# A transformer block on eight cores: Q projection interleaved with layer norm, and the O transposes of attention reordered

## Chip, cores and metric

The kernel runs on all 8 cores of one Trainium2 chip; each core handles 4 of the 32 sequences and does the same work, with no exchange between cores. The metric is the device time in microseconds of the slowest core; lower is better.

## The reference

For each sequence of 2048 tokens with 1024 features: a layer norm, causal attention of 16 heads of 64, and a gated feed-forward part whose operands are rounded to 4-bit floats in blocks of 16. Both read the same normalized input, and both are added to x.

```python
xn = _layernorm(x, axis=-1)
# attention
q = (xn @ Wq).reshape(Bb, Tt, H, hs).transpose(0, 2, 1, 3)
k = (xn @ Wk).reshape(Bb, Tt, H, hs).transpose(0, 2, 1, 3)
v = (xn @ Wv).reshape(Bb, Tt, H, hs).transpose(0, 2, 1, 3)
scores = jnp.einsum('bhqd,bhkd->bhqk', q, k) / np.sqrt(hs)
attn = softmax(where(causal, scores, -inf))
o = jnp.einsum('bhqk,bhkd->bhqd', attn, v)
o = jnp.swapaxes(o.reshape(Bb, Tt, H * hs), 1, 2).reshape(Bb, Tt, H * hs)
# feed-forward, fp4_linear rounds both operands
h = silu(fp4_linear(xn, w_gate)) * fp4_linear(xn, w_up)
x = x + o @ Wp + fp4_linear(h, w_down)
```

## The kernel before

A first part rounds and transposes the three feed-forward weights once. Then a loop runs over the 4 sequences (`bi`, called batches here), with five stages, each a block of its own: every engine gets a program of its own, and a block ends when all have ended. The order on each engine is written out by hand, and engines wait for each other on counters.

**Stage A** (from L278) goes over 16 tiles `st` of 128 tokens. VectorE takes the statistics (`bn_stats`, L340 to L346); ScalarE makes `rstd` with Ln and Exp (L314, L316); VectorE normalizes (L350) and rounds the tile to 4 bits (`quant`, 17 operations); ScalarE casts the unrounded tile (L322); TensorE transposes both versions into `ptA` (L368, L371); ScalarE copies them to `xnTZ` and `xqb` (L327, L331). SP stores `xqb`, and only then issues the next load of x but one tile behind (L299, L303). ScalarE's program goes tile by tile: Ln, Exp, cast, two copies.

**Stage B** (from L379) projects. POOL waits for all stores of stage A (L391), then loads Wq into `wbuf`; Wk and Wv follow into the same buffer when the last product of the matrix before is done. TensorE makes 32 products of Q, 32 of K and 32 of V, each of 8 matmuls of 512 columns, in two banks of `pq`. ScalarE evicts Q and K (L443), VectorE V (L457).

**Stage C** (from L474) is attention. TensorE's list is `order`, VectorE's is `dvor`. For each head `h` and chunk `c` of 512 queries there are c + 1 sets of scores `("sc", h, c, g)` of 4 matmuls (L568) into one tile `ps` of four banks; ScalarE takes the exp of each set (L616), and the next set waits for it. VectorE multiplies the last set of a chunk by the causal mask (`msk`, L632). `("av", h, c)` multiplies by V with 4c + 4 matmuls (L586) into one of two banks of `pav` and waits for the mask. VectorE copies the result (`avev`, L644) to `OTs`. Then `("tp", h, qt)`, 16 per head, transposes 128 queries of it into one of two banks of `ptC` (L601), and VectorE divides by the softmax sum (`oev`: a reciprocal, L654, and a multiplication, L656). Transpose `qt` waits for `oev` of `qt` − 2. The transposes of head h − 1 are spread over head h:

```python
order: sc(h,0,0) av(h-1,3) sc(h,1,0) av(h,0) sc(h,1,1) tp(h-1,0..3)
       sc(h,2,0) av(h,1) sc(h,2,1) tp(h-1,4..7) sc(h,2,2) tp(h-1,8..11)
       sc(h,3,0) av(h,2) sc(h,3,1) tp(h-1,12..15) sc(h,3,2) sc(h,3,3)
dvor:  avev(h-1,3) msk(h,0) oev(h-1,0..3) avev(h,0) msk(h,1) oev(h-1,4..7)
       avev(h,1) msk(h,2) oev(h-1,8..11) avev(h,2) oev(h-1,12..15) msk(h,3)
```

Head 0 has no transposes inside; those of head 15 stand at the end. The fourth stage multiplies by Wp, the fifth is the feed-forward part; the change doesn't touch them.

Of the kernel before, what the change touches and what calls it, by code (L numbers as in the profile page):

```python
# [7 lines left out]
F32 = mybir.dt.float32  # L8
BF16 = mybir.dt.bfloat16
# [5 lines left out]
T = 2048  # L15
# [91 lines left out]
def build_program():  # L107
# [159 lines left out]
    for bi in range(NBATCH):  # L267
        with nc.sbuf_tensor(f"xnTZ{bi}", [128, KD * T], BF16) as xnTZ, \
# [4 lines left out]
            with nc.sbuf_tensor(f"xt{bi}", [128, 2 * D], F32) as xt2, \  # L273
                 nc.sbuf_tensor(f"xn{bi}", [128, D], F32) as xnt, \
                 nc.sbuf_tensor(f"xnb{bi}", [128, D], BF16) as xnb, \
                 nc.sbuf_tensor(f"xqb{bi}", [128, D], BF16) as xqb, \
                 nc.psum_tensor(f"ptA{bi}", [128, 2048], BF16) as ptA, \
                 nc.Block() as b:  # L278
                sdvA, sacA, speA = sdv.v, sac.v, spe.v
                a0 = [axl.s[0].v, axl.s[1].v]  # L280
                as0 = ascr.s[0].v
                a_ld = lambda st: a0[st % 2] + 16 * (st // 2 + 1)
                a_i1 = lambda st: sdvA + 3 * st + 1
                a_ixn = lambda st: sdvA + 3 * st + 2
                a_i2 = lambda st: sdvA + 3 * st + 3
                a_rst = lambda st: sacA + 3 * st + 1
                a_xnb = lambda st: sacA + 3 * st + 2
                a_ev = lambda st: sacA + 3 * st + 3
                a_tp = lambda st: speA + st + 1
# [17 lines left out]

                @b.scalar
                def _(s):
                    for st in range(NT):  # L310
                        s.wait_ge(sdv.h, a_i1(st))
                        if st >= 1:
                            s.wait_ge(sdv.h, a_ixn(st - 1))
                        s.activation(rstd[:], bnag[:, 1:2], AF.Ln)  # L314
                        s.drain()
                        s.activation(rstd[:], rstd[:], AF.Exp, scale=-0.5  # L316
                                     ).then_inc(sac.h, 1)
                        s.drain()
                        s.wait_ge(sdv.h, a_ixn(st))
                        if st >= 1:  # L320
                            s.wait_ge(spe.h, a_tp(st - 1))
                        s.copy(xnb[:], xnt[:]).then_inc(sac.h, 1)  # L322
                        s.drain()
                        s.wait_ge(spe.h, a_tp(st))
                        if st >= 1:
                            s.wait_ge(ascr.s[0].h, as0 + 16 * st)
                        s.copy(  # L327
                            ap(xnTZ, st * 128, [[KD * T, 128], [T, KD], [1, 128]]),
                            ptA[:, 0:1024])
                        s.drain()  # L330
                        s.copy(xqb[:], ptA[:, 1024:2048]).then_inc(sac.h, 1)  # L331
                        s.drain()
                sac.v += 3 * NT

                @b.vector
                def _(v):
                    for st in range(NT):
# [20 lines left out]
                sdv.v += 3 * NT  # L358

                @b.tensor  # L360
                def _(t):
                    for st in range(NT):
                        t.wait_ge(sdv.h, a_i2(st))
                        t.wait_ge(sac.h, a_xnb(st))
                        if st >= 1:
                            t.wait_ge(sac.h, a_ev(st - 1))
                        for kc in range(KD):
                            t.transpose(ptA[:, kc * 128:(kc + 1) * 128],  # L368
                                        xnb[:, kc * 128:(kc + 1) * 128], ident[:])
                        for kc in range(KD):  # L370
                            ins = t.transpose(  # L371
                                ptA[:, 1024 + kc * 128:1024 + (kc + 1) * 128],
                                xqb[:, kc * 128:(kc + 1) * 128], ident[:])
                        ins.then_inc(spe.h, 1)
                spe.v += NT

            with nc.psum_tensor(f"pq{bi}", [128, 1024], F32) as pq, \
                 nc.sbuf_tensor(f"wbuf{bi}", [128, KD * D], BF16) as wbuf, \
                 nc.Block() as b:  # L379
                speB, sdvB, sacB = spe.v, sdv.v, sac.v  # L380
                bw0 = bwl.s[0].v
                asB = ascr.s[0].v
                b_wld = lambda wi: bw0 + 16 * (wi + 1)
                b_mm = lambda gi: speB + gi + 1
                b_eva = lambda gi: sacB + gi + 1
                b_evv = lambda gi: sdvB + gi - 64 + 1
                b_last = {0: b_mm(31), 1: b_mm(63), 2: b_mm(95)}

                @b.gpsimd
                def _(g):  # L390
                    g.wait_ge(ascr.s[0].h, asB)  # L391
                    for wi, wsrc in enumerate((Wq_d, Wk_d, Wv_d)):
                        if wi > 0:
                            g.wait_ge(spe.h, b_last[wi - 1])
                        bwl.issue(g.dma_start(
                            ap(wbuf, 0, [[KD * D, 128], [D, KD], [1, D]]),
                            ap(wsrc.tensor, 0, [[D, 128], [128 * D, KD], [1, D]])))

                @b.tensor
                def _(t):  # L400
                    gi = 0
                    for wi in range(2):
                        t.wait_ge(bwl.s[0].h, b_wld(wi))
                        for oc in range(KD):
                            for tc in range(4):
                                if gi >= 2:
                                    t.wait_ge(sac.h, b_eva(gi - 2))
                                bank = (gi % 2) * 512
                                for kc in range(KD):
                                    ins = t.matmul(  # L410
                                        pq[:, bank:bank + 512],
                                        wbuf[:, kc * D + oc * 128:kc * D + (oc + 1) * 128],
                                        xnTZ[:, kc * T + tc * 512:kc * T + (tc + 1) * 512],
                                        start=(kc == 0), stop=(kc == KD - 1))
                                ins.then_inc(spe.h, 1)
                                gi += 1
                    t.wait_ge(bwl.s[0].h, b_wld(2))
                    for st in range(NT):
                        for nc2 in range(2):
                            if gi in (64, 65):  # L420
                                t.wait_ge(sac.h, b_eva(gi - 2))
                            else:
                                t.wait_ge(sdv.h, b_evv(gi - 2))
                            bank = (gi % 2) * 512
                            for kc in range(KD):
# [6 lines left out]
                            gi += 1  # L432
                spe.v += 96

                @b.scalar
# [32 lines left out]
            with nc.sbuf_tensor(f"expT{bi}", [128, 28 * 512], BF16) as expT, \  # L468
# [543 lines left out]
```

## Time and profile before

| what | us |
|---|---|
| median of 2 runs | 12,311.57 (12,285.46 to 12,337.68) |
| profiled execution, its own time | 12,357.88 |
| its span, slowest of 8 cores | 12,356.4 (others from 12,230.2) |
| busy: TensorE matmul, VectorE, ScalarE | 5,578.7, 6,737.4, 2,092.4 |
| batch 0: stage A to the first product of Q | 1280 to 1804.7 |
| batch 0: products of Q, K and V | 1804.7 to 2035 |
| batch 0: attention | 2035 to 2833 |
| batch 0: product with Wp, then feed-forward | 2833 to 2953, then to 4059 |

The four batches look alike. No engine is busy all the time, so a stage's length is read from the chain of waits inside it, not from shares of busy time. A row of the timeline has the start, the duration, the engine, the line, the operation and its operands, how many instructions are merged, and in brackets how long the engine sat idle before and what ended that. A matmul's duration includes its way through the array, so starts of neighbours lie closer than durations say.

### The profile page before, as it was taken

Reading aid. Unit: us, or ns where it says so; the run is one execution under the profiler, and the core shown is the slowest. Engines: PE = TensorE matmul, PEld = TensorE weight load, DVE = VectorE, ACT = ScalarE, POOL = GpSimd, SP = SyncE. Lnnn points to the kernel's source line nnn. Section 1 sums busy time; section 2 is a strip of 40 time slices with the busy share of each in tenths; the row PEclk is TensorE's granted clock in tenths of the full one; section 3 lists DMA queues with packets and bytes.
Section 4 is the critical chain, followed back from the end, with each engine's and each line's share of the span. In section 5 each row is a group of like instructions: output and inputs, shape, how many; then the busy total and the mean of one; then the engine's idle time right before and its main releaser. Section 6 shows DMA issues by size and latency. Waiting matters only on the chain. (4 is left out here: it accounts for less than half of the span.)

```text
span 12356.4 us, 76550 instructions; the slowest of 8 cores (12230.2 to 12356.4 us)
## 1 busy us (share of the span) xinstructions
PE 5578.7 (45%) x21884; PEld 2342.2 (19%) x22160; DVE 6737.4 (55%) x8066; ACT 2092.4 (17%) x2071; POOL 15.5 (0%) x22
## 2 busy tenths in 40 slices
PE   0000027664555027664555027664555027665555
PEld 0000012222222012222222012222222012222222
DVE  8889541234777641334777641234777642234777
ACT  0000112330101112330101112330101112330100
POOL 0000000000000000000000000000000000000000
PEclk9999997666777557666777557666777557667777
DMA  0110110003000010003000010003000010003000
GB/s 31 44 49 26 41 26 16 12 11 104 24 30 29 26 26 17 12 11 104 28 26 29 26 26 17 11 12 103 30 24 29 26 26 17 12 13 106 24 30 26
DMA packets 378824, 394.51 MB, mean 32 GB/s; under 512 B 273712, under 2 KB 273712, under 8 KB 377392
## 3 DMA queue, kind: packets, MB, share of 16 engines
q1 hardware_dynamic: 361776, 356.04, 9.5%
q0 software_dynamic: 16640, 33.56, 1.6%
q8 instruction: 192, 3.15, 0.1%
q14 instruction: 216, 1.77, 0.0%
HBM read 305.14 MB, written 117.96 MB: 34 GB/s over the span
## 5 line engine op out<-in xcount | busy, mean ns | idle before, releaser
L858 PE MATMUL pg<-wgE,xqld 128*128 128x512 bf16 (+1 forms) x2948 | 848.7, 439 | 1945.5 <-DVE hh L963 1699.6
L616 ACT ACTIVATE expT<-ps 128x2048 bf16<-128x2048 f32 x640 | 1201.3, 1877 | 1818.2 <-PE ps L568 1815.8
L568 PE MATMUL ps<-QT,KT 64*128 64x512 bf16 x2560 | 930.0, 499 | 384.7 <-ACT expT L616 374.1
L586 PE MATMUL pav<-expT,Vb 128*65 128x512 bf16 x2560 | 928.5, 534 | 237.5 <-DVE expT L632 237.5
L368 PE MATMUL ptA<-ident,xnb 128*128 128x128 bf16 x512 | 64.8, 307 | 1914.5 <-DVEq L357 1914.5
L963 DVE TENSOR_TENSOR hh<-hh,pu 128x512 f32<-128x512 f32 (+1 forms) x384 | 247.0, 643 | 1106.4 <-ACT hh L915 1060.3
L915 ACT ACTIVATE hh<-pg 128x512 f32<-128x512 f32 (+1 forms) x384 | 215.8, 562 | 3536.6 <-PE pu L864 3524.9
L891 PE MATMUL pdn<-wdE,hqT 128*128 128x512 bf16 x2752 | 763.5, 444 | 75.8 <-ACT hqT L924 65.5
L858 PEld LDWEIGHTS pg<-wgE,xqld 128*128 128x128 bf16 x3072 | 340.4, 114 | 2384.4 <-issue 2212.0
L864 PE MATMUL pu<-wuE,xqld 128*128 128x512 bf16 (+1 forms) x3072 | 781.7, 405 | 0.0
L632 DVE TENSOR_TENSOR expT<-expT,mstrip 128x2048 bf16<-128x2048 bf16 x256 | 313.7, 1225 | 643.3 <-ACT expT L616 622.9
L644 DVE CAST OT<-pav 65x512 bf16<-65x512 f32 x256 | 175.7, 686 | 793.8 <-PE pav L586 765.1
L259 PE MATMUL ptW<-ident,wqt 128*128 128x128 bf16 x528 | 65.8, 306 | 1193.3 <-DVEq L225 1188.9
L410 PE MATMUL pq<-xnTZ,wbuf 128*128 128x512 bf16 x2004 | 522.6, 429 | 147.9 <-DMA wbuf<-Wq 83.1
L457 DVE CAST Vb<-pq 128x512 bf16<-128x512 f32 x128 | 88.7, 693 | 884.1 <-PE pq L426 884.1
L654 DVE RECIPROCAL rcp<-ptC 128x1 f32<-128x1 bf16 x1024 | 171.9, 168 | 669.7 <-PE ptC L601 536.1
L586 PEld LDWEIGHTS pav<-expT,Vb 128*65 128x65 bf16 x2560 | 366.8, 153 | 822.7 <-issue 757.9
L368 PEld LDWEIGHTS ptA<-ident,xnb 128*128 128x128 bf16 x512 | 49.6, 139 | 1930.4 <-issue 1930.4
L864 PEld LDWEIGHTS pu<-wuE,xqld 128*128 128x128 bf16 x3072 | 337.6, 110 | 403.3 <-issue 189.0
L891 PEld LDWEIGHTS pdn<-wdE,hqT 128*128 128x128 bf16 x2816 | 306.8, 111 | 512.8 <-issue 313.7
L568 PEld LDWEIGHTS ps<-QT,KT 64*128 64x128 bf16 x2560 | 232.3, 109 | 892.4 <-issue 810.0
L601 PE MATMUL ptC<-ident,OT 65*128 65x65 bf16 x1024 | 173.1, 211 | 505.6 <-DVE Osb L656 501.2
(72 smaller groups left out, 7823.2 us busy)
## 6 DMA issues: line engine op xcount, KB each, us to landing
xt<-x SPq DMA_DIRECT2D x64, 512.0 KB, 4.1
y_scr<-ysb SPq DMA_DIRECT2D x128, 256.0 KB, 2.1
xtE<-x SPq DMA_DIRECT2D x64, 512.0 KB, 6.7
ytE<-y_scr SPq DMA_DIRECT2D x64, 512.0 KB, 6.0
out<-outE SPq DMA_DIRECT2D x64, 512.0 KB, 3.8
wgE<-wgq_t SPq DMA_DIRECT2D x4, 5632.0 KB, 20.9
wuE<-wuq_t SPq DMA_DIRECT2D x4, 5632.0 KB, 38.3
wdE<-wdq_t SPq DMA_DIRECT2D x4, 5632.0 KB, 54.7
```

What stands on the lines that cost most here:

```text
L410: ins = t.matmul(pq[:, bank:bank + 512], wbuf[:, kc * D + oc * 128:kc * D + (oc + 1) * 128], xnTZ[:, kc * T + tc * 512:kc * T + (tc + 1) * ...
L568: ins = t.matmul(ps[:, i * 512:(i + 1) * 512], KTb[hb:hb + 64, ho * T + kt * 128:ho * T + (kt + 1) * 128], QTb[hb:hb + 64, ho * T + c * 51 ...
L586: ins = t.matmul(pav[0:65, bank:bank + 512], Vb[:, (h * NT + kt) * 65:(h * NT + kt) * 65 + 65], expT[:, kp * 512:(kp + 1) * 512], start=(k ...
L601: ins = t.transpose(ptC[:, (qt % 2) * 1024:(qt % 2) * 1024 + 65], OTs[0:65, qt * 128:(qt + 1) * 128], ident[0:65, 0:65])
L616: s.activation(expT[:, ecol:ecol + 2048], ps[:], AF.Exp, scale=0.125).then_inc(sac.h, 1)
L632: v.tensor_tensor(expT[:, mcol:mcol + 2048], expT[:, mcol:mcol + 2048], ap(mstrip, 384, [[896, 128], [-128, 4], [1, 512]]), ALU.mult).then ...
L644: v.tensor_copy(OTs[0:65, c * 512:(c + 1) * 512], pav[0:65, bank:bank + 512]).then_inc(sdv.h, 1)
L858: t.matmul(pg[:, bank:bank + icw], xqld[:, (st % 2) * D + kc * 128:(st % 2) * D + (kc + 1) * 128], wgE[:, kc * I + io:kc * I + io + icw], ...
L864: ins = t.matmul(pu[:, bank:bank + icw], xqld[:, (st % 2) * D + kc * 128:(st % 2) * D + (kc + 1) * 128], wuE[:, kc * I + io:kc * I + io + ...
L891: ins = t.matmul(pdn[:, bank:bank + 512], hqT[:, kc2 * 128:(kc2 + 1) * 128], wdE[:, kc2 * D + nc2 * 512:kc2 * D + (nc2 + 1) * 512], start= ...
L915: s.activation(hhh[:, coff:coff + icw], pg[:, bank:bank + icw], AF.Silu).then_inc(sac.h, 1)
L963: v.tensor_tensor(hhh[:, coff:coff + icw], hhh[:, coff:coff + icw], pu[:, bank:bank + icw], ALU.mult).then_inc(sdv.h, 1)
```

## The change

Stages A and B become one block. POOL waits for the transfers of the batch before, then loads Wq at once; Wk and Wv are loaded as before. TensorE's program becomes one list: after every fourth tile of stage A it makes the 8 products of Q for those 512 tokens. ScalarE's list has their 8 evictions at the same place, between the copies of that tile and Ln of the next. K and V follow behind the last tile, K with its loops the other way round.

In attention, the four groups of transposes move to directly behind av(h−1,3), av(h,0), av(h,1) and av(h,2), and VectorE's list follows: each group of `oev` stands directly behind its `avev`, ahead of the mask. The wait of `avev` for the transposes of the head before is deleted. The core of the diff:

```diff
+                peo = []
+                for st in range(NT):
+                    peo.append(("tpA", st, 0))
+                    if st % 4 == 3:
+                        peo += [("q", oc, st // 4) for oc in range(KD)]
+                peo += [("k", oc, tc) for tc in range(4) for oc in range(KD)]
+                peo += [("v", st, nc2) for st in range(NT) for nc2 in range(2)]
...
+                aco = []
+                for st in range(NT):
+                    aco += [("rst", st, 0), ("xnb", st, 0), ("aev", st, 0)]
+                    if st % 4 == 3:
+                        aco += [("qe", oc, st // 4) for oc in range(KD)]
+                aco += [("ke", oc, tc) for tc in range(4) for oc in range(KD)]
...
+                @b.gpsimd
+                def _(g):
+                    for hh_, vv_ in fence_vals:
+                        g.wait_ge(hh_, vv_)
+                    for wi, wsrc in enumerate((Wq_d, Wk_d, Wv_d)):
+                        if wi == 1:
+                            g.wait_ge(spe.h, b_q(KD - 1, 3))
+                        elif wi == 2:
+                            g.wait_ge(spe.h, b_k(KD - 1, 3))
...
                     order.append(("sc", h, 0, 0))
                     if h >= 1:
                         order.append(("av", h - 1, 3))
+                        order += [("tp", h - 1, qt) for qt in range(0, 4)]
                     order.append(("sc", h, 1, 0))
                     order.append(("av", h, 0))
+                    if h >= 1:
+                        order += [("tp", h - 1, qt) for qt in range(4, 8)]
                     order.append(("sc", h, 1, 1))
-                    if h >= 1:
-                        order += [("tp", h - 1, qt) for qt in range(0, 4)]
                     order.append(("sc", h, 2, 0))
                     order.append(("av", h, 1))
-                    order.append(("sc", h, 2, 1))
-                    if h >= 1:
-                        order += [("tp", h - 1, qt) for qt in range(4, 8)]
-                    order.append(("sc", h, 2, 2))
                     if h >= 1:
                         order += [("tp", h - 1, qt) for qt in range(8, 12)]
+                    order.append(("sc", h, 2, 1))
+                    order.append(("sc", h, 2, 2))
                     order.append(("sc", h, 3, 0))
                     order.append(("av", h, 2))
-                    order.append(("sc", h, 3, 1))
                     if h >= 1:
                         order += [("tp", h - 1, qt) for qt in range(12, 16)]
+                    order.append(("sc", h, 3, 1))
...
                     if h >= 1:
                         dvor.append(("avev", h - 1, 3))
+                        dvor += [("oev", h - 1, qt) for qt in range(0, 4)]
                     dvor.append(("msk", h, 0))
-                    if h >= 1:
-                        dvor += [("oev", h - 1, qt) for qt in range(0, 4)]
                     dvor.append(("avev", h, 0))
-                    dvor.append(("msk", h, 1))
                     if h >= 1:
                         dvor += [("oev", h - 1, qt) for qt in range(4, 8)]
+                    dvor.append(("msk", h, 1))
                     dvor.append(("avev", h, 1))
-                    dvor.append(("msk", h, 2))
                     if h >= 1:
                         dvor += [("oev", h - 1, qt) for qt in range(8, 12)]
+                    dvor.append(("msk", h, 2))
...
                             v.wait_ge(spe.h, c_av(h, c))
-                            if h >= 1:
-                                v.wait_ge(spe.h, c_tp(h - 1, 4 * c + 3))
```

## Rows read from the trace of the kernel before

**Rows 1.** Waits: engine, line, awaited one: us in total, times, longest.

```profile
ACT expT L616 <- PE ps L568: 1815.8, 635, 6.0
...
PE pq L410 <- DMA wbuf<-Wq: 83.1, 4, 23.2
```

**Rows 2.** Timeline of ScalarE, end of tile 2 and start of tile 3, batch 0.

```profile
1372.88 1.01 ACT L331 COPY xqb<-ptA 128x1024 bf16<-128x1024 bf16 x1
1380.87 0.20 ACT L314 ACTIVATE rstd<-bnag 128x1 f32<-128x1 f32 x1 [6.98 <-DVE bnag L346]
```

**Rows 3.** Windows, Q products: stretch, us, PE busy, PEld busy, clock, DMA, GB/s.

```profile
1804.70:1870.80 66.10, 65.34 (x250) 27.22 (x254) 0.86 0.00 1
4581.70:4651.00 69.30, 68.61 (x250) 28.09 (x254) 0.79 0.00 1
7358.60:7427.20 68.60, 67.70 (x250) 27.78 (x254) 0.80 0.00 1
10133.80:10191.20 57.40, 56.60 (x250) 25.15 (x254) 0.97 0.00 1
```

**Rows 4.** The same view, start of the first Q run.

```profile
1804.70:1808.20 3.50, 3.49 (x9) 1.25 (x9) 1.00 0.00 0
1808.20:1822.00 13.80, 13.64 (x63) 6.08 (x63) 1.00 0.01 1
```

**Rows 5.** Timeline of ScalarE in attention: one head of batch 0.

```profile
2316.62 1.88 ACT L616 ACTIVATE expT<-ps 128x2048 bf16<-128x2048 f32 x1 [2.10 <-PE ps L568]
2323.05 1.88 ACT L616 ACTIVATE expT<-ps 128x2048 bf16<-128x2048 f32 x1 [4.55 <-PE ps L568]
2326.58 1.88 ACT L616 ACTIVATE expT<-ps 128x2048 bf16<-128x2048 f32 x1 [1.65 <-PE ps L568]
...
2337.25 1.88 ACT L616 ACTIVATE expT<-ps 128x2048 bf16<-128x2048 f32 x1 [5.65 <-PE ps L568]
...
2348.02 1.88 ACT L616 ACTIVATE expT<-ps 128x2048 bf16<-128x2048 f32 x1 [4.92 <-PE ps L568]
2353.25 1.88 ACT L616 ACTIVATE expT<-ps 128x2048 bf16<-128x2048 f32 x1 [3.35 <-PE ps L568]
...
2364.35 1.88 ACT L616 ACTIVATE expT<-ps 128x2048 bf16<-128x2048 f32 x1 [2.10 <-PE ps L568]
```

**Rows 6.** Timeline of TensorE, the same head.

```profile
2316.45 5.53 PE L586 MATMUL pav<-expT,Vb 128*65 128x512 bf16 x16
...
2324.49 1.02 PE L586 MATMUL pav<-expT,Vb 128*65 128x512 bf16 x4 [1.54 <-DVE expT L632]
...
2331.74 3.60 PE L586 MATMUL pav<-expT,Vb 128*65 128x512 bf16 x8 [2.12 <-DVE expT L632]
...
2345.24 0.22 PE L601 MATMUL ptC<-ident,OT 65*128 65x65 bf16 x1 [3.88 <-DVE Osb L656]
2345.89 0.22 PE L601 MATMUL ptC<-ident,OT 65*128 65x65 bf16 x1 [0.44 <-DVE Osb L656]
2346.04 1.89 PE L568 MATMUL ps<-QT,KT 64*128 64x512 bf16 x4
2347.85 4.33 PE L586 MATMUL pav<-expT,Vb 128*65 128x512 bf16 x12
2352.12 1.03 PE L568 MATMUL ps<-QT,KT 64*128 64x512 bf16 x4
```

**Rows 7.** Timeline of VectorE, the same head.

```profile
2322.16 0.69 DVE L644 CAST OT<-pav 65x512 bf16<-65x512 f32 x1 [5.96 <-PE pav L586]
2323.01 1.23 DVE L632 TENSOR_TENSOR expT<-expT,mstrip 128x2048 bf16<-128x2048 bf16 x1 [0.16 <-issue]
...
2346.80 0.25 DVE L656 TENSOR_SCALAR Osb<-ptC,rcp 128x64 bf16<-128x64 bf16 x1
```

**Rows 8.** Timeline of TensorE at the end of batch 0's attention: transposes of head 15.

```profile
2800.75 0.32 PE L601 MATMUL ptC<-ident,OT 65*128 65x65 bf16 x2 [1.12 <-DVE OT L644]
...
2802.34 0.19 PE L601 MATMUL ptC<-ident,OT 65*128 65x65 bf16 x1 [0.47 <-DVE Osb L656]
```

More of the change, by code:

```diff
@@ L285, in build_program, with pq_prev_done @@
                 a_i2 = lambda st: sdvA + 3 * st + 3
[L286 to L289, printed above, removed]
+                b_ve = lambda gi: sdvA + 48 + gi + 1
+                def pq_prev_done(t, gbi):
+                    if gbi < 2:
+                        return
+                    j = gbi - 2
+                    if j < 32:
+                        t.wait_ge(sac.h, b_qe(j % 8, j // 8))
+                    elif j < 64:
+                        j -= 32
+                        t.wait_ge(sac.h, b_ke(j % 8, j // 8))
+                    else:
+                        t.wait_ge(sdv.h, b_ve(j - 64))
                 fence_vals = [(s.h, s.v) for d in ALL_DS for s in d.s]
@@ L306, in _ @@
                             ap(xqb, 0, [[D, 128], [128, KD], [1, 128]])))
+                @b.gpsimd
[7 more added lines that the diff above has]
+                            g.wait_ge(spe.h, b_k(KD - 1, 3))
+                        bwl.issue(g.dma_start(
+                            ap(wbuf, 0, [[KD * D, 128], [D, KD], [1, D]]),
+                            ap(wsrc.tensor, 0, [[D, 128], [128 * D, KD], [1, D]])))
@@ L308, in _ @@
                 @b.scalar
                 def _(s):
[L310 to L332, printed above, removed]
@@ L335, in _ @@
                 @b.vector
                 def _(v):
+                    v.wait_ge(axl.s[0].h, a0[0])
                     for st in range(NT):
@@ L357, in _ @@
                         v.nop().then_inc(sdv.h, 1)
-                sdv.v += 3 * NT
+                    for st in range(NT):
+                        for nc2 in range(2):
+                            gi = 64 + st * 2 + nc2
+                            v.wait_ge(spe.h, b_v(st, nc2))
+                            bank = (gi % 2) * 512
+                            v.tensor_copy(
+                                ap(Vb, ((nc2 * 8) * NT + st) * 65,
+                                   [[H * NT * 65, 128], [NT * 65, 8], [1, 64]]),
+                                pq[:, bank:bank + 512]).then_inc(sdv.h, 1)
+                            v.drain()
@@ L360, in _ @@
+                    v.memset(ap(Vb, 64, [[H * NT * 65, 128], [NT * 65, H],
+                                         [65, NT], [1, 1]]), 1.0)
+                    v.drain()
                 @b.tensor
                 def _(t):
[L362 to L423, printed above, removed]
@@ L431, in _ @@
                             ins.then_inc(spe.h, 1)
[L432 to L466 removed]
+                spe.v += NT + 96
+                sac.v += 3 * NT + 64
+                sdv.v += 3 * NT + 32
             with nc.sbuf_tensor(f"expT{bi}", [128, 28 * 512], BF16) as expT, \
```

147 lines of the change are left out of this document (116 added, 31 removed).

## The prediction, made before the changed kernel had run

> **What bounds the kernel now.** I read the waits first, then the timeline of each engine across the places the change touches, then the matmul windows of the Q projection. The waits [rows 1] say where the two edited stages lose time: ScalarE waits 1815.8 us in attention for TensorE's scores, and TensorE waits 83.1 us, four times, for Wq. In attention the chain is exp, scores, exp: there is one score tile of four banks, so a set of scores waits for the exp before it, and the exp waits for all four matmuls. What else TensorE does between two sets shows as the distance between two exps. One head, first exp to the same exp of the next head, is 2364.35 − 2316.62 = 47.73 us [rows 5], ten distances: 6.43, 3.53, 3.14, 7.53, 3.98, 6.79, 5.23, 3.14, 3.98, 3.98 (an exp of 1.88 plus the idle time before the next; the third, fifth, eighth and ninth are read from the gaps between the rows shown). The other heads of the trace repeat this, mean 47.78. A plain score step is 3.14 where TensorE runs at 2.4 GHz and 3.98 at 1.2 GHz.
>
> Before attention, stage A is paced by VectorE, and each tile starts with a pause: ScalarE ends the tile's last copy and gets the next rstd operand 6.98 us later [rows 2]. Then Q, K, V run on TensorE alone.
>
> **Stage A and Q: what goes.** The load of Wq moves to the head of stage A on POOL's queue, 0.5 ms before it is needed. The 83.1 us of waits [rows 1] shrink to what the last tile's two ScalarE copies take, 2 × 1.01 [rows 2] and some latency, 2.4 each: −73.5. Wk and Wv are issued on POOL behind the same events as before and stay exposed.
>
> Three of four chunks of Q (64 matmuls each) move into stage A. The four Q runs of now last 66.1, 69.3, 68.6 and 57.4, sum 261 [rows 3]. A chunk alone: its start is slow, 9 matmuls in 3.5, then 63 take 13.8, 0.219 each [rows 4], so 3.5 + 55 × 0.219 = 15.5; at the pace of the runs whose mean clock is 0.79 or 0.80 [rows 3], (69.3 − 3.5) / 247 = 0.266 each behind the start, 18.1, say 18.0. I take the middle, 16.8. Behind stage A one chunk per batch is left, 4 × 16.8 = 67: −194.
>
> **What it adds there.** ScalarE works its list in order: after the two copies of tile 3 come eight evictions of Q, and only then Ln and Exp of tile 4. VectorE does the statistics of tile 4 and then waits for that rstd; its eighteen remaining operations, and through them TensorE's transposes and the next x load, wait behind it. So a chunk hides only in the 6.98 us [rows 2] which now cover the x load and the statistics: 16.8, plus at most one ScalarE copy (1.01) and 0.1 of latency, minus 6.98, is 10.9 late; twelve times: +131. SP's queue is not touched: its stores wait for the copies, which stand ahead of the evictions. Tile 0's x load now lands beside Wq's transfer; x is issued first, I take 2 us per batch, +8, with bounds of nothing and the 18 us that Wq is waited for now. The block boundary that goes lay inside the Wq wait. Sum for A and Q: −73.5 − 194 + 131 + 8 = −128. With chunks of 18.0 it is −73.5 − 189 + 145 + 8 = −109; with chunks of 15.5 and an undisturbed x load −73.5 − 199 + 115 = −157. These are its ends; an x load held up by the whole 18 adds 65 more.
>
> A rule on the pace of the chunks: the rows have 0.79 and 0.80 as mean clock for batches 2 and 3, 0.97 for batch 4 [rows 3]. The Trainium skill (TensorE: Matmul & The Clock Gate, Part 1) states a current limit that takes a die to 13/16 of the clock once three of its cores run dense matmuls, as long as they do. The trace agrees for the middle batches, not for the last. By it every chunk runs at the slower end above; by the row of batch 4, at the faster one.
>
> **Attention: the new order.** Now the four groups of O transposes each stand behind a set of scores, under the exp of those scores. They move right behind the AV products, and VectorE's list moves with them, masks last. Nothing is added or removed; the deleted wait was implied by VectorE's own order. But the third transpose of a group needs the first one's eviction (two ptC banks), and that eviction now stands behind the copy of the AV result just produced. So AV, copy, evictions, transposes and scores become one serial chain:
>
> - After AV(h−1,3): 1.12 to the first transpose, 1.59 to the fourth [rows 8], 0.15 to the scores [rows 6]: 2.86.
> - After AV 0, 1, 2: copy 0.18 later (2321.98 to 2322.16) [rows 6, 7], 0.69 long, a gap of 0.16 [rows 7], one eviction step of 0.65, another 0.65, 0.15 [rows 6]: 2.48.
> - Mask 0 waits for four evictions: fourth transpose to the end of its eviction 1.16 (2345.89 to 2347.05), a gap of 0.2, mask 1.23, 0.25 to the AV [rows 6, 7].
>
> What is gained: AV 1 no longer waits 2.12 for its mask, and the stall of 3.88 behind mask 2 goes [rows 6].
>
> The clock must be chosen. A run of matmuls after pauses starts slow: of the sixteen AV matmuls of 5.53 us nine went at 0.427 and seven at 0.216, behind four slow scores; the Q run was slow for nine matmuls in all [rows 4, 6]. Those are my ends for an unbroken run, scores included: 4 or 9 slow AV matmuls; I take 6.5, which gives AV 3 5.00, AV 1 3.28 and AV 2 4.12, against 5.53, 3.60 and 4.33 [rows 6]. Scores right after such a run and its chain I take fast (exp 1.13 after their start), as those at 2352.12; AV 0, after two pauses, slow, four matmuls 1.86, and plain steps slow: 2.12 of pause was enough for the slow 3.60 [rows 5, 6].
>
> The ten distances, first AV 0.17 before the first exp [rows 5, 6]:
>
> 1. −0.17 + 5.00 + 2.86 + 1.13 = 8.82.
> 2. AV 0 starts at −0.17 + 5.00 + 1.12 + 1.59 + 1.16 + 0.2 + 1.23 + 0.25 = 10.38; + 1.86 + 2.48 + 1.98 (slow scores to exp, 2346.04 to 2348.02) = 16.70: 7.88.
> 3. 3.98.
> 4. −0.17 + 3.28 + 2.48 + 1.13 = 6.72.
> 5. and 6. 3.98 each.
> 7. −0.17 + 4.12 + 2.48 + 1.13 = 7.56.
> 8. to 10. 3.98 each.
>
> The sum is 54.86 against 47.73: +7.13. Head 0 of a batch has no transposes and the tail is unchanged, so 15 heads of 4 batches: 60 × 7.13 = +428. Bounds: 4 slow matmuls in each run, 53.3, +332; 9 slow ones (all 8 of AV 1) and both fast sets of scores slow, 57.9, +613.
>
> **Sum.** +428 − 128 = +300. The profiled execution took 12,357.9 (span 12,356.4, 1.5 around it); it is 46 above the median of the runs, so the 12,658 of that execution answer to 12,311.6 + 300 = 12,612 by the median: I predict 12,610. With all bounds: +332 − 157 = +175 to +613 − 109 + 65 = +569.
>
> **Rivals.**
>
> - *TensorE stays fast in attention.* If the transposes next to the AV runs keep the clock at 2.4 GHz all head, the same walk gives 45.2 per head (7.84, 6.16, 3.14, 5.77, 3.14, 3.14, 6.63 and three of 3.14: AV matmuls at 0.216, and AV 1 and 2 wait half a microsecond for their masks): −155 − 128 = −283, 12,030, faster. Against it: the clock is at its lower level after pauses of 2.12 now, and the new chains leave pauses of 2.5 to 2.9. It decides once a head is under 49.9, where attention pays back A's 128. Chance 0.04.
> - *Half of that:* the clock falls later than I assume, a head of 50 to 52.5, net 0 to +160: about 12,400. Chance 0.12.
> - *The slow end:* scores after the chains are slow and long runs turn fast late, net +400 to +569: about 12,800. For it: four transposes over 2.5 us are little work. Chance 0.11.
> - *Q hides wholly in stage A:* if ScalarE's evictions did not hold back rstd, the 131 go: +169, 12,480. Against it: the list puts rstd behind them. The Trainium skill (same page, Architectural detail, engine queue depths) calls ScalarE's queue strictly first in, first out; by it this can't be, and the trace shows nothing on ScalarE out of its list's order. Chance 0.05.
>
> **How the numbers follow.** The forecast (net +175 to +400) has 0.68: own range 12,490 to 12,710. The range 12,470 to 12,740 leaves out the first rival, most of the second and most of the slow end, about 0.2. A measurement of this kernel can tell about 2%, 246 us, from no change, that is 12,558. Of the forecast's 0.68, 0.53 lies above it; with the slow end, slower 0.64. Same: 0.15 + 0.12 + 0.05 = 0.32. Faster 0.04.
>
> **What would show it.** Per head: about 54.9 us between like exps, the distances 1, 2 and 7 longer by some 2.4, 4.3 and 2.3, the sixth down from 6.79 to 3.98; VectorE copies ahead of every group of evictions. Stage A: TensorE's wait for Wq gone, and ScalarE's Ln of tiles 4, 8 and 12 some 18 us after the copy ahead of the evictions, not 7. Wrong it would be if a head is under 52, or if Ln of those tiles isn't late.

## The result, and the profile after

The changed kernel takes 12,682.9 us (median of 9 runs, 12,648.5 to 12,737.5) against 12,285.3 (8 runs): a ratio of 1.032, interval 1.030 to 1.034. It is slower, as forecast; the number forecast was 12,610 and the range 12,470 to 12,740. Its profiled execution took 12,682.86 us, span 12,681.3. That of before took 12,357.9, which is 73 above the median of its eight runs, so the two profiled executions lie only 325 apart. The forecast was added to the median of two runs, 12,311.6; on the median of eight the same +300 would have been 12,585, and the change measured is +398.

Cut at three points that every core's trace has (start of stage A's statistics, first and last exp of attention), mean of the eight cores, summed over the four batches, in us:

| kernel | A, Q, K, V to the first exp | attention | behind it | one head |
|---|---|---|---|---|
| before | 2915.8 | 3013.6 | 5078.6 | 47.77 |
| after | 2772.2 | 3519.5 | 5068.6 | 56.17 |
| difference | −144 | +506 | −10 | +8.40 |
| forecast | −128 | +428 | 0 | +7.13 |

"One head" is the mean distance between like exps, heads 1 to 15. Sixty heads of 8.40 are 504: the loss is all there. The differences sum to 352 and not to the 398 between the medians, because the profiled execution of before was above its own median. Attention hardly depends on the core (3012 to 3017 before, 3514 to 3527 after); the first column does, with the clock granted to Q, K and V: 2876 to 2961 before and 2753 to 2806 after, and the four cores with the highest clock of either kernel (0 to 3 before, 4 to 7 after) differ by 131 and not by 144.

The waits of after (engine, line, awaited one: us in total, times, longest) say the same. This row answers to the first of [rows 1]: 1815.8 became 2325.1, longer by 509.

```profile
ACT expT L659 <- PE ps L611: 2325.1, 636, 9.2
```

The wait of TensorE for Wq, 83.1 us in [rows 1], is gone.

**Stage A.** The timeline of ScalarE around tile 3 of batch 0 (start, us, engine, line, operation, in brackets the idle time before and what ended it), first the end of tile 2, as in [rows 2]:

```profile
1372.61 1.01 ACT L387 COPY xqb<-ptA 128x1024 bf16<-128x1024 bf16 x1
1380.40 0.20 ACT L366 ACTIVATE rstd<-bnag 128x1 f32<-128x1 f32 x1 [6.78 <-DVE bnag L420]
...
1403.67 1.01 ACT L387 COPY xqb<-ptA 128x1024 bf16<-128x1024 bf16 x1
...
1421.28 0.59 ACT L394 CAST QT<-pq 128x512 bf16<-128x512 f32 x1 [1.14 <-PE pq L473]
1422.05 0.20 ACT L366 ACTIVATE rstd<-bnag 128x1 f32<-128x1 f32 x1 [0.19 <-issue]
```

Behind tile 2, Ln starts 7.79 us after the start of the last copy; behind tile 3 it starts 18.38 after it, straight behind the eighth eviction and waiting for nothing else. The Q chunk itself, on TensorE:

```profile
1404.83 16.36 PE L473 MATMUL pq<-xnTZ,wbuf 128*128 128x512 bf16 x64 [2.38 <-ACT xqb L387]
```

In the mean over all cores and batches, it is 41.1 to 41.4 us from the statistics of tiles 4, 8 and 12 to those of the next tile, against 31.3 to 31.4 at the same tiles of before: 9.9 late, twelve times, +119.

**Attention.** ScalarE's exps, two heads of batch 0, in the view of [rows 5]; the head of 2261.67 lasts 55.74 us, that of 2317.41 lasts 56.75:

```profile
2261.67 1.88 ACT L659 ACTIVATE expT<-ps 128x2048 bf16<-128x2048 f32 x1 [2.38 <-PE ps L611]
2272.19 1.88 ACT L659 ACTIVATE expT<-ps 128x2048 bf16<-128x2048 f32 x1 [8.64 <-PE ps L611]
...
2317.41 1.88 ACT L659 ACTIVATE expT<-ps 128x2048 bf16<-128x2048 f32 x1 [2.10 <-PE ps L611]
2326.64 1.88 ACT L659 ACTIVATE expT<-ps 128x2048 bf16<-128x2048 f32 x1 [7.35 <-PE ps L611]
2334.65 1.88 ACT L659 ACTIVATE expT<-ps 128x2048 bf16<-128x2048 f32 x1 [6.14 <-PE ps L611]
...
2345.59 1.88 ACT L659 ACTIVATE expT<-ps 128x2048 bf16<-128x2048 f32 x1 [5.08 <-PE ps L611]
...
2362.22 1.88 ACT L659 ACTIVATE expT<-ps 128x2048 bf16<-128x2048 f32 x1 [6.79 <-PE ps L611]
...
2374.16 1.88 ACT L659 ACTIVATE expT<-ps 128x2048 bf16<-128x2048 f32 x1 [2.10 <-PE ps L611]
```

TensorE over the same stretch, the view of [rows 6]:

```profile
2261.22 6.20 PE L629 MATMUL pav<-expT,Vb 128*65 128x512 bf16 x16
...
2270.21 1.89 PE L611 MATMUL ps<-QT,KT 64*128 64x512 bf16 x4
2272.86 1.89 PE L629 MATMUL pav<-expT,Vb 128*65 128x512 bf16 x4 [0.77 <-DVE expT L675]
...
2297.88 4.08 PE L629 MATMUL pav<-expT,Vb 128*65 128x512 bf16 x12
...
2317.24 5.50 PE L629 MATMUL pav<-expT,Vb 128*65 128x512 bf16 x16
2323.80 0.32 PE L644 MATMUL ptC<-ident,OT 65*128 65x65 bf16 x2 [1.05 <-DVE OT L685]
2324.73 0.19 PE L644 MATMUL ptC<-ident,OT 65*128 65x65 bf16 x1 [0.62 <-DVE Osb L697]
2325.39 0.19 PE L644 MATMUL ptC<-ident,OT 65*128 65x65 bf16 x1 [0.46 <-DVE Osb L697]
2325.51 1.03 PE L611 MATMUL ps<-QT,KT 64*128 64x512 bf16 x4
2328.38 1.89 PE L629 MATMUL pav<-expT,Vb 128*65 128x512 bf16 x4 [1.84 <-DVE expT L675]
...
2331.87 0.22 PE L644 MATMUL ptC<-ident,OT 65*128 65x65 bf16 x1 [1.49 <-DVE Osb L697]
...
2353.39 5.33 PE L629 MATMUL pav<-expT,Vb 128*65 128x512 bf16 x12
```

AV, copy, evictions, transposes and scores follow one another, with TensorE idle in each chain: 1.05, 0.62 and 0.46 behind AV 3, 1.49 ahead of the third transpose behind AV 0. The same AV run takes 5.50 in one head and 6.20 in the other, and 4.08 or 5.33: the difference is how many of its matmuls go at 1.2 GHz. VectorE's side of the chain behind AV 3, where mask 0 comes behind the copy and the four evictions, and AV 0 (2272.86 above) behind mask 0:

```profile
2267.52 0.69 DVE L685 CAST OT<-pav 65x512 bf16<-65x512 f32 x1 [6.91 <-PE pav L629]
2268.76 0.17 DVE L695 RECIPROCAL rcp<-ptC 128x1 f32<-128x1 bf16 x1 [0.55 <-PE ptC L644]
...
2270.97 0.25 DVE L697 TENSOR_SCALAR Osb<-ptC,rcp 128x64 bf16<-128x64 bf16 x1
2271.38 1.23 DVE L675 TENSOR_TENSOR expT<-expT,mstrip 128x2048 bf16<-128x2048 bf16 x1 [0.16 <-issue]
```

The granted clock over the two heads (windows: stretch, us, PE busy, PEld, VectorE, ScalarE, POOL, clock, DMA) is 0.62; over the head of [rows 5] it was 0.68.

```profile
2261.67:2317.41 55.74, 34.30 (x97) 11.80 (x96) 14.35 (x40) 18.77 (x11) 0.00 (x0) 0.62 0.05 10
2317.41:2374.16 56.75, 34.13 (x97) 11.80 (x97) 14.34 (x40) 18.77 (x10) 0.00 (x0) 0.62 0.05 10
```

### The profile page after: what moved, and what is told of

The parts are those of the page before. It is cut to its first block and busy times, and to the rows that moved or that the text cites. A ratio compares the mean times of both kernels' runs of the same rounds, so it can differ in the third digit from the quotient of the medians.

```text
span 12681.3 us, 76998 instructions; the slowest of 8 cores (12617.7 to 12681.3 us)
## 1 busy us (share of the span) xinstructions
PE 5782.0 (46%) x22160; PEld 2397.5 (19%) x22160; DVE 6738.4 (53%) x8066; ACT 2087.2 (16%) x2067; POOL 15.4 (0%) x22
## 5 line engine op out<-in xcount | busy, mean ns | idle before, releaser
L659 ACT ACTIVATE expT<-ps 128x2048 bf16<-128x2048 f32 x640 | 1201.3, 1877 | 2325.2 <-PE ps L611 2325.1
L611 PE MATMUL ps<-QT,KT 64*128 64x512 bf16 x2560 | 1067.9, 561 | 830.4 <-ACT expT L659 820.2
L629 PE MATMUL pav<-expT,Vb 128*65 128x512 bf16 x2560 | 997.9, 566 | 91.1 <-DVE expT L675 91.1
L92 DVE SCALAR_TENSOR_TENSOR cA_s<-cA_s,cB_s 128x1408 f32<-128x1408 f32 (+1 forms) x252 | 366.4, 1454 | 19.1 <-issue 0.4
L96 DVE TENSOR_TENSOR cA_s<-cA_s,cB_s 128x1408 f32<-128x1408 f32 (+1 forms) x252 | 366.2, 1453 | 19.3 <-issue 0.9
```

The lines of the kernel that those rows point to most:

```text
L92: v.scalar_tensor_tensor(cA, cA, 0.5, cB, ALU.mult, ALU.add)
L96: v.tensor_tensor(cA, cA, cB, ALU.add)
L611: ins = t.matmul(ps[:, i * 512:(i + 1) * 512], KTb[hb:hb + 64, ho * T + kt * 128:ho * T + (kt + 1) * 128], QTb[hb:hb + 64, ho * T + c * 51 ...
L629: ins = t.matmul(pav[0:65, bank:bank + 512], Vb[:, (h * NT + kt) * 65:(h * NT + kt) * 65 + 65], expT[:, kp * 512:(kp + 1) * 512], start=(k ...
L659: s.activation(expT[:, ecol:ecol + 2048], ps[:], AF.Exp, scale=0.125).then_inc(sac.h, 1)
```

## Experiments

The theory: the two halves of the change are independent. The merge of stages gains, less what the late rstd gives back; the new order loses because it puts copy, evictions and transposes in series between an AV run and the next scores. The rival for the loss in attention: the clock. By it the chains cost mostly because their pauses drop TensorE to 1.2 GHz, so that work put into the pauses would win the time back. For each kernel the table has the ratio to before, measured beside it, with its interval, and the columns of the table above. By the 2% that the prediction takes as the least that can be told from no change, e1 and e3 are no change and e6, e7 and e11 lie at the edge; what an edit does is therefore read from the columns on the right, above all from attention, where the cores of a run agree within 22 us.

| kernel | median us | ratio | to first exp | attention | one head |
|---|---|---|---|---|---|
| e1 merge only | 12,187.7 | 0.989 (0.984 to 0.995) | 2781 | 3016 | 47.76 |
| e2 order only | 12,801.7 | 1.040 (1.035 to 1.045) | 2915 | 3522 | 56.27 |
| e3 copies last | 12,471.4 | 1.013 (1.008 to 1.017) | 2762 | 3303 | 52.62 |
| e11 mask 0 first | 12,589.5 | 1.022 (1.019 to 1.025) | 2792 | 3398 | 54.07 |
| e5 fill the chains | 12,706.8 | 1.033 (1.030 to 1.037) | 2804 | 3486 | 55.63 |
| e10 fill three chains | 12,690.9 | 1.031 (1.029 to 1.034) | 2779 | 3502 | 55.87 |
| e7 rstd first | 12,068.7 | 0.979 (0.975 to 0.984) | 2651 | 3016 | 47.78 |
| e6 e7 and fill | 12,067.2 | 0.981 (0.978 to 0.985) | 2646 | 3016 | 47.78 |
| e8 e7 and AV in pieces | 11,524.5 | 0.938 (0.934 to 0.942) | 2653 | 2533 | 39.82 |
| e9 e8 and fill | 11,033.4 | 0.897 (0.895 to 0.900) | 2653 | 2053 | 31.53 |

### One half at a time: e1 and e2

e1 has the new stage A and projection, and `order` and `dvor` of before; e2 the reverse. Both expectations take their sizes from the profile of after, so what they test is whether the halves add up.

> The change without its attention part: Q is made inside stage A, attention keeps the order of before. Theory (the two parts are independent; the merge gains what the Wq wait and three quarters of Q cost, less the late rstd): the profile of the changed kernel has 154 us less from the start of stage A to the first exp, over four batches, so about 12,285 - 154 = 12,130, ratio 0.987; heads of 47.8 us. Rival (the merge gains less than that, because later stages give it back): 12,285 or more.

> The change without its stage A part: stages A and B as before, attention in the new order. Theory (attention alone carries the loss): the profile of the changed kernel has 506 us more from first to last exp, so about 12,285 + 506 = 12,790, ratio 1.041, heads of 56.2 us. My prediction's size for it was +428, 12,713. Rival (the loss comes from both parts together): less than 12,600.

Alone, the merge gains 135 us to the first exp and the order costs 509 in attention; together 144 and 506, and the 9 between the two gains is within what the clock of Q, K and V makes of them. So the halves don't act on each other, and the merge is not what makes the kernel slow. The median of e1 lies 58 above its expectation (runs from 12,138 to 12,230), that of e2 12 above.

### The chain: e3 and e11

e3 changes three lines of VectorE's list, the copies of AV 0, 1 and 2, from ahead of their group of evictions to behind it; e11 one line, mask 0.

```diff
 # e3
-                    dvor.append(("avev", h, 0))
                     if h >= 1:
                         dvor += [("oev", h - 1, qt) for qt in range(4, 8)]
+                    dvor.append(("avev", h, 0))
 # ... the same for 1 and 2
 # e11
+                    dvor.append(("msk", h, 0))
                     if h >= 1:
                         dvor.append(("avev", h - 1, 3))
                         dvor += [("oev", h - 1, qt) for qt in range(0, 4)]
-                    dvor.append(("msk", h, 0))
```

> The changed kernel, but on VectorE the copies of AV 0, 1 and 2 stand behind the four evictions of their group instead of ahead of them. TensorE's order is the same. Theory of the serial chain (copy, eviction, transpose, eviction, transpose, scores): the copy with its start, 0.18 + 0.69 us, leaves three chains per head, 2.5 us per head, 60 heads: about -150 us against the changed kernel, 12,530, heads of 53.6. Rival (the heads are long because the scores behind the pauses run at 1.2 GHz, and a shorter chain changes nothing of that): less than 50 us gained, heads above 55.3.

> The changed kernel, but on VectorE mask 0 of a head stands ahead of the copy of AV 3 and its four evictions, not behind them. TensorE's order is the same. Theory (in distance 2, AV 0 waits for a mask that sits behind four evictions): AV 0 follows its scores without a wait, distance 2 falls by 0.8 to 1.5 us, 60 heads, -50 to -90 us against the changed kernel, about 12,610. Rival (AV 0 waits for nothing that matters, or what it gains is given back by slower matmuls): distance 2 stays within 0.4 us of 7.4, less than 30 us gained.

e3 is 211 us faster than after by the medians and 216 in attention, more than expected. The third transpose of each group now waits 0.70 instead of 1.49, as this row of TensorE's timeline of e3 shows (AV 0, batch 0):

```profile
2242.10 0.22 PE L644 MATMUL ptC<-ident,OT 65*128 65x65 bf16 x1 [0.70 <-DVE Osb L697]
```

Three times the 0.85 of a copy and its gap are 2.55 of the 3.55 us per head; the other 1.0 came with it as faster matmuls (over the slowest core's heads AV 3 has 8.1 slow matmuls in the mean, where after has 9.8, and distance 8 fell from 3.99 to 3.37). e11 is 93 us faster by the medians and 121 in attention, where 50 to 90 had been expected: distance 2 fell from 7.49 to 5.14, a head to 54.07. AV 0 now waits for no mask, which had cost 1.3 per head (77 us of 60 heads on the slowest core of after); the rest of the 2.1 per head is faster matmuls again, AV 0 being slow in 28 of 64 heads instead of in all. So both edits show the chain, and both times something like a third of the gain is faster matmuls and not the length taken out. If they add up, which no run tests, they answer for 5.65 of the 8.40 per head; the other 2.75 is argued from the rows alone.

### The clock: e5, e10 and e6

These add matmuls whose result nobody reads, into the bank of `pav` that is free at that time. e5 puts 5 or 6 into each chain of the changed order, e10 leaves out those behind AV 0, e6 puts 36 per head into the pauses of the order of before (with e7's stage A).

```diff
 # e5, the group behind av(h, 1)
-                        order += [("tp", h - 1, qt) for qt in range(8, 12)]
+                        order += [("tp", h - 1, qt) for qt in range(8, 10)]
+                        order.append(("dum", h, 1, 5, 0))
+                        order.append(("tp", h - 1, 10))
+                        order.append(("dum", h, 1, 1, 1))
+                        order.append(("tp", h - 1, 11))
```

> The changed kernel with extra matmuls of 512 columns, whose results nothing reads, in TensorE's pauses inside the four chains of a head: three ahead of the first group of transposes, two inside it, six inside each of the other groups, all into the bank of AV that is free. Everything else is as in the changed kernel. Theory (beyond the serial chains, the heads are long because the pauses let TensorE fall to 1.2 GHz, so that scores and AV behind them are slow): the distances 1, 2, 4 and 7 of a head fall by 0.3 to 1.2 us each, 2 to 3 us per head, about -150 us against the changed kernel, 12,530. Rival (the level of the clock is not what the scores behind the chains cost): no gain, or a loss of some us per head for the added work, 12,680 or more.

> As the changed kernel with extra matmuls in the chains, but without those in the chain behind AV 0, where the run before showed them at 1.2 GHz and longer than the pause that they fill (distance 2 8.6 instead of 7.4). Theory (the level of the clock behind the chains of AV 3, AV 1 and AV 2 is the part of the loss that my walk had too small): distances 1, 4 and 7 keep the shorter times of that run, together about 1.1 us per head below the changed kernel, distance 2 is back at 7.4: heads of about 55, -70 us, 12,610. Rival (the clock isn't it): 12,680 or more.

> The merge with rstd ahead of the evictions, attention in the order of before, with 36 extra matmuls per head in TensorE's longer pauses (ahead of AV 0 and AV 1, ahead of the third transposition of the third group, behind the third and the fourth scores of chunk 3). Theory (a plain step costs 3.14 at 2.4 GHz and 3.98 at 1.2 GHz, and the pauses decide which): heads fall from 47.8 to 42 or 43 us, 64 heads, about -320 us against the same kernel without them, 11,750. Rival (the pauses are filled, but the heads stay, since waits for masks and evictions set their length, or the clock stays low under more work): 12,000 or more.

All three missed: by the medians none gained, and attention became 33, 17 and 0 us shorter. In e5 distance 1 fell from 9.80 to 9.34, distance 4 from 7.00 to 6.59 and distance 7 from 7.98 to 7.65, but the fill behind AV 0 was itself slow, and distance 2 rose from 7.49 to 8.54. That fill in TensorE's timeline:

```profile
2266.57 2.31 PE L643 MATMUL pav<-QT,KT 64*128 64x512 bf16 x5
```

e10 took just that fill out, and the head stayed at 55.9. Distances 4 and 7 went back to 6.92 and 7.84. Distance 1 was 9.43, but distance 2 was 7.87 where after has 7.49, so that their sum is 17.30, as in after (17.29): AV 0 waits for mask 0 and mask 0 for the four evictions, whatever the scores before them do. TensorE's timeline of e10, AV 3 to AV 0 of one head:

```profile
2266.03 5.56 PE L656 MATMUL pav<-expT,Vb 128*65 128x512 bf16 x16
2271.53 0.82 PE L641 MATMUL pav<-QT,KT 64*128 64x512 bf16 x3
...
2274.36 1.03 PE L625 MATMUL ps<-QT,KT 64*128 64x512 bf16 x4
2277.08 1.89 PE L656 MATMUL pav<-expT,Vb 128*65 128x512 bf16 x4 [1.68 <-DVE expT L702]
```

The scores are fast there, and AV 0 still waits 1.68 for its mask and runs slow. In e6 a head of the old order stays at 47.78, that of e7: distance 4 fell from 7.58 to 7.15, while 7, 8 and 9 rose from 5.18 to 5.40, from 3.14 to 3.40 and from 3.98 to 4.18, with the fill itself slow there. That gains and losses cancel to the hundredth is chance. So the clock behind the chains is part of what a chain costs, but these three fills of some of the pauses didn't win it back. The rival falls in the form in which it was put.

### rstd ahead of the evictions: e7

e1 with Ln and Exp of the next tile ahead of the eight evictions in ScalarE's list:

```diff
                 for st in range(NT):
-                    aco += [("rst", st, 0), ("xnb", st, 0), ("aev", st, 0)]
-                    if st % 4 == 3:
-                        aco += [("qe", oc, st // 4) for oc in range(KD)]
+                    aco.append(("rst", st, 0))
+                    if st % 4 == 0 and st > 0:
+                        aco += [("qe", oc, st // 4 - 1) for oc in range(KD)]
+                    aco += [("xnb", st, 0), ("aev", st, 0)]
+                aco += [("qe", oc, 3) for oc in range(KD)]
```

> As the merge alone (attention in the order of before), but on ScalarE Ln and Exp of the next tile stand ahead of the eight evictions of Q. Theory (the chunk of Q shows only because rstd of tiles 4, 8 and 12 stands behind the evictions): the 10.2 us by which those tiles are late go, twelve times, 122 us below the merge alone: about 12,010, tiles of 31 us throughout. Rival (TensorE itself, busy with Q, or the evictions held up by rstd make the tile late anyway): as the merge alone, 12,130.

It took 119 us off e1 by the medians and 130 to the first exp; the spacing of the tiles gives 122 for the late rstd. ScalarE's timeline of e7, tile 3 to tile 4:

```profile
1404.14 1.01 ACT L389 COPY xqb<-ptA 128x1024 bf16<-128x1024 bf16 x1
1411.87 0.20 ACT L368 ACTIVATE rstd<-bnag 128x1 f32<-128x1 f32 x1 [6.71 <-DVE bnag L422]
```

It is 7.73 from copy to Ln, as behind any other tile, and 31.0 to 31.1 from tiles 4, 8 and 12 to the next.

### A third order: e8 and e9

If a chain behind a long AV run is what costs, the AV runs should be cut up. e8 gives every set of scores nearly the same company: two transposes (for eight sets of ten), and the four AV matmuls of the set two before it. Each AV piece needs only an exp, or a mask, that is long done. `Osb` is doubled, the store of a head waits for the reload of the one before, and `avev` waits again for the transposes of the head before. e9 adds two matmuls with unread results behind each piece but the first of a batch.

```diff
+                for k in range(NS + 4):
+                    if k < NS:
+                        order.append(("sc",) + sets[k])
...
+                            order += [("tp", hh, qt) for qt in range(q0, q1)]
+                            dvor += [("oev", hh, qt) for qt in range(q0, q1)]
+                    if 2 <= k < NS + 2:
+                        h, c, g = sets[k - 2]
+                        order.append(("av", h, c, g))
+                        if g == c:
+                            dvor.append(("avev", h, c))
 # e9
+                        if (h, c) != (0, 0):
+                            order.append(("dum", h, c, g))
```

> The merge with rstd ahead of the evictions, and a third order of attention: every set of scores is followed by two transposes and by four AV matmuls of the set two before it, so that neither a mask nor a copy nor an eviction stands between two sets; the output tile of a head has two buffers. No extra work. Theory (what TensorE does between two sets of scores makes the distance of two exps; where it fits under one exp, the distance is the plain step): ten distances of 3.14 (2.4 GHz) to 3.98 (1.2 GHz), heads of 31.4 to 39.8 us instead of 47.8, 64 heads, -510 to -1050 us against the same kernel with the order of before, 11,020 to 11,560. Rival (VectorE's list, with its masks and sixteen evictions per head, or the store of the output, becomes the chain): heads of 45 us or more, 11,900.

> The order with AV in pieces of four matmuls, and two extra matmuls of 512 columns behind each piece, whose results nothing reads. Without them all ten distances of a head were 3.98, the step at 1.2 GHz, with TensorE idle for a short while in each. Theory (only TensorE's pauses keep the clock at 1.2 GHz there): unbroken work lifts the clock to 2.4 GHz, and there scores, AV, transposes and the extra matmuls fit under the exp with room: distances of 3.14, heads of 31.4, 64 heads of -8.4, about -540 us, 10,990. Rival (the clock stays low, or the chip holds it below the upper level under more work on all cores): the step grows to 4.3 or more, 11,700 or above.

In e8 every distance is 3.98, on every core a head is between 39.8 and 40.1, and TensorE has no pause over 0.27 in the head shown. Its timeline and the window of one head (columns as above):

```profile
2199.62 1.86 PE L592 MATMUL ps<-QT,KT 64*128 64x512 bf16 x4 [0.18 <-ACT expT L645]
2201.41 0.29 PE L630 MATMUL ptC<-ident,OT 65*128 65x65 bf16 x2
2201.51 1.90 PE L615 MATMUL pav<-expT,Vb 128*65 128x512 bf16 x4
...
2201.58:2241.38 39.80, 37.79 (x99) 10.30 (x98) 14.36 (x40) 18.77 (x11) 0.00 (x0) 0.50 0.07 14
```

The clock is 0.50 in the whole window, and at that level the step is exp (1.88), scores (1.86) and two hand-overs; TensorE fits the rest beside the exp. Of the 544 us against e7, 483 are in attention and most of the rest behind the last exp, where less work is left. Which of the pieces, the spread transposes and the freed mask brings how much, no run separates. In e9, the same two views, and ahead of the window of a head one of the first head of a batch:

```profile
2200.17 1.02 PE L595 MATMUL ps<-QT,KT 64*128 64x512 bf16 x4 [0.55 <-ACT expT L661]
2201.12 0.24 PE L646 MATMUL ptC<-ident,OT 65*128 65x65 bf16 x2
2201.20 1.03 PE L631 MATMUL pav<-expT,Vb 128*65 128x512 bf16 x4
2202.16 0.60 PE L611 MATMUL pav<-QT,KT 64*128 64x512 bf16 x2
...
1966.02:1993.00 26.98, 26.98 (x73) 7.89 (x72) 8.86 (x28) 11.27 (x7) 0.00 (x0) 0.50 0.00 1
...
2201.29:2232.69 31.40, 25.80 (x119) 8.22 (x117) 14.36 (x41) 18.79 (x11) 0.00 (x0) 1.00 0.08 17
```

In the head shown the clock is 1.00, every step 3.14, a head 31.40. Head 0 of a batch is longer, 43.4 us on every core, and head 1 up to 33.8; the mean of the table is 31.53. In head 0 the clock is 0.50 and, from the fourth exp on, TensorE has no pause at all until the clock has risen: busy 26.98 of 26.98, at 4.60 a step. That fits the theory of this run. e9 beats both kernels, 10.3% below before, and it does so with 20 matmuls more per head.

## Why the prediction was right, and where it was off

**Stage A and Q: the mechanism right, the number in part by luck.** Forecast −128, measured −144, or −131 on the cores with the highest clock; errors of both signs cancelled. The wait for Wq is gone. The late rstd was put at 10.9 per chunk and +131; the tiles show 9.9 and +119, because a chunk lasts 15.9 in the mean over all cores and batches (14.9 to 16.9; 16.36 in the row shown) where 16.8 had been taken: 15.9 + 1.11 − 6.98 = 10.0. e7, which takes only that away, gives 119 to 130. The rival by which Q hides wholly in stage A needed ScalarE to let Ln past the evictions; the row of Ln behind the eighth eviction says no, and the list of e7 had to be changed for it.

What Q was to bring was too large. The four runs of [rows 3], 261 in all, are those of core 6, the slowest. Cores 0 to 5 of the same trace make the 256 matmuls of Q in 57 to 58 us in every batch, 231 in all; only core 7 resembles core 6. The view of [rows 3] for core 4, second batch, beside 69.30 at a clock of 0.79 on core 6:

```profile
4558.90:4616.80 57.90, 57.00 (x256) 25.19 (x256) 0.97 0.00 1
```

So the slower pace, which the prediction also reads off core 6 alone, was that of two cores of eight. With 231 and four chunks of 15.9 the gain of Q is 167 and not 194. Against that, tile 0's x load did not pay the 2 us per batch: from its issue to the statistics it takes 4.4 instead of 3.9 in the first batch and 3.5 to 3.6 instead of 3.9 in the others. The other x loads land 0.26 sooner than before (4.06 against 4.32), 15 us over 60 tiles; why, the runs don't tell. The terms are then −73.5 − 167 + 119 − 15 = −137.

**Attention: the mechanism right, one term too small.** The parts of the chains came out as worked out: 1.05 to the first transpose behind AV 3 where 1.12 was taken, 1.59 from the first to the fourth transpose, the third transpose held up by the copy, mask 0 behind four evictions, and steps that hold neither AV nor transposes at 3.98; the sixth distance fell from 6.79 to 3.98, as forecast. e3 and e11 price two of these by themselves. The distances, forecast and as the mean of heads 1 to 14 of the four batches on the slowest core:

| distance | 1 | 2 | 4 | 7 | the other six | sum |
|---|---|---|---|---|---|---|
| forecast | 8.82 | 7.88 | 6.72 | 7.56 | 23.88 | 54.86 |
| after | 9.80 | 7.49 | 7.00 | 7.98 | 23.90 | 56.17 |

The term that was too small is the choice of 6.5 slow matmuls at the start of each long AV run, with fast scores behind its chain. From the spacing of the matmuls over all heads of that core, AV 3 has 9.8 slow matmuls in the mean (6 to 13; most often 8, 9 or 12), AV 2 has 8.0 (5 or 6, or 11), and AV 1 is slow from end to end in 59 heads of 64. A slow matmul costs 0.211 more than a fast one (0.427 less 0.216), so AV 3 is (9.8 − 6.5) × 0.211 = 0.70 longer, AV 2 0.32 and AV 1 up to 0.32. The scores behind AV 3's chain, taken fast, were slow in some heads, 1.89 against 1.03 in the rows of after. In distance 1 both add up, +0.98. In distance 2 the second goes again, −0.39: AV 0 starts when mask 0 is done, whether the scores before it were fast or slow. The two distances together are 0.59 over the forecast, about AV 3's 0.70. Distance 7 is up 0.42, most of it AV 2's 0.32, and distance 4 is up 0.28. The sum, 1.3 per head, times 60 is the 78 us between +428 and +506. It lies inside the bounds that 4 and 9 slow matmuls had given (+332 and +613), but AV 3 by itself does not: its mean of 9.8 is past the nine taken as the upper end.

The 6.5 was the middle of two ends, but the two were not equally near. The nine slow matmuls were those of AV 3 itself, behind the same four slow scores; the four were worked out from a Q run, whose first nine matmuls stand 0.427 apart (the clock of 1.00 that [rows 4] has for that stretch doesn't fit this spacing, and the spacing decides). With the three AV runs as [rows 6] have them, 5.53, 3.60 and 4.33 in place of 5.00, 3.28 and 4.12, the head would have been 54.86 + 0.53 + 0.32 + 0.21 = 55.92, within 0.25 of the measured one. Where a row shows the same instructions behind the same pause, it is the estimate, and not one end of a range.

**The rival by which TensorE stays fast** would have given 45.2 per head. It did not come, and e2 and the windows exclude it: the clock of a head fell from 0.68 to 0.62. **The slow end** had net +400 to +569 and 12,800. The time lies between the forecast and it, but the change by the medians, +398, lies at the edge between the two: it is by luck, the 26 us by which the median of two runs was above that of eight, that the number came nearer to the time than that.

## What to carry over

On engines that work a list in order, an instruction is moved with all that stands behind it: before an edit, walk the list of each engine from the moved instruction to the next one that another engine waits for (rstd behind eight evictions cost 119 us, a copy ahead of four evictions, three times per head, 211 us, a mask behind four evictions 93 us). Give each step of the pacing loop an equal share of the side work rather than a long run in some and pauses in others: the order with AV in pieces of four made a head 39.8 instead of 47.8. Only then look at the clock: fill was worth 8.3 us per head in the even loop and at most 0.5 in the uneven ones. And read a rate from every core before building on it: the Q runs of the slowest core were 13% longer than those of six others.

## What the runs showed of the hardware

- A busy engine is not a fast one, and the clock depends on what went before. In e8 TensorE was busy 37.79 of 39.80 us with a pause of 0.18 to 0.27 in each step, and its clock stayed at 1.2 GHz in all heads of all cores. e9 has two more matmuls per step and begins at 1.2 GHz too; there its steps of 4.60 leave TensorE no pause (26.98 of 26.98 us busy). On every core and in every batch it worked at least 33 us without one, and in that time the clock rose to 2.4 GHz. From then to the end of the batch's attention it stayed there, although TensorE was now busy less, 25.80 of 31.40, with pauses of 0.55 to 0.60 in each step. Whether the missing pauses or the added work raised it, the two runs don't separate.
- The Trainium skill (TensorE: Matmul & The Clock Gate, Why this matters for your kernels) advises to leave no long idle gaps between bursts so that the clock does not drop. e9 agrees with it: its clock did not drop. e8 is a case that the advice doesn't cover: there the clock is already down, and pauses of 0.18 to 0.27, shorter than those of e9, go with a clock that doesn't rise.
- In the uneven orders the clock falls and rises several times in a head: in after, a run of sixteen AV matmuls has between 6 and 13 slow matmuls at its start although nothing interrupts it, and like heads differ, mostly in turn (5.50 and 6.20; 4.08 and 5.33). What decides which, the runs don't tell.
- The 36 fill matmuls per head of e6, put into some of the pauses, brought no lasting rise: a head stayed at 47.78.
